# Third quarter of each expert's W2 in split fp16 halves, and relu outputs cast to high halves by ScalarE

**Profile.** How to read it: one execution, slowest core, us unless ns; L and a number is a source line. 1 busy time by engine, 2 the same in 40 slices (tenths; PEclk the granted TensorE clock), 3 DMA queues, 4 the chain that set the end, 5 groups by cost and what they waited for, 6 DMA issues and landing times.

```text
span 806.1 us, 19497 instructions
## 1 busy us (share of the span) xinstructions
PE 764.1 (95%) x7747; PEld 513.2 (64%) x7763; DVE 559.9 (69%) x1251; ACT 393.2 (49%) x648; POOL 147.1 (18%) x377
## 2 busy tenths in 40 slices
PE   6998999999999999988789999999999999999994
PEld 4556665666566665655547777766677776667772
DVE  4476667766666667666779777757777977777780
ACT  3434333343344333334327766456766676676660
POOL 1254332233233332111110000010111111011110
PEclk9999999999999999999999999999999999999998
DMA  8999866666667666755249999959999999999920
GB/s 324 400 414 415 303 227 213 253 231 204 231 244 253 215 215 208 298 203 202 90 156 366 369 392 380 379 178 361 371 371 374 381 385 368 391 365 371 376 101 13
DMA packets 45910, 233.60 MB, mean 290 GB/s; under 512 B 9028, under 2 KB 9284, under 8 KB 21264
## 3 DMA queue, kind: packets, MB, share of 16 engines
q1 hardware_dynamic: 38848, 216.04, 71.5%
q0 software_dynamic: 5120, 13.16, 4.2%
q10 hardware_dynamic: 1872, 3.41, 1.1%
HBM read 219.44 MB, written 16.84 MB: 293 GB/s over the span
## 4 chain that ended last, share of the span: by engine, by line
PE 82%; DVE 7%; DMA 5%; ACT 2%; issue 2%; POOL 1%; another core or an unknown queue 0%; SPq 0%; DVEq 0%; POOLq 0%; ACTq 0%
PE out_fc_ps L722 14%; PE u_att_ps L628 7%; PE q_routing_ps L505 6%; PE scores_ps L535 6%; PE q_routing_ps L506 5%; PE q_routing_ps L507 5%; PE out_fc_ps L505 5%; PE out_fc_ps L507 5%; PE out_fc_ps L506 5%; PE k_self_scores_ps L507 4%; PE k_self_scores_ps L506 4%; PE k_self_scores_ps L505 4%; DMA x_to_add<-x 3%; PE transposes_a_ps L514 2%; PE transposes_b_ps L514 2%
## 5 line engine op out<-in xcount | busy, mean ns | idle before, releaser
L900 DVE SCALAR_TENSOR_TENSOR ions_then_split_chunks<-raw_weights,ions_then_split_chunks 128x2048 f16<-128x2048 f32 x64 | 145.2, 2286 | 54.7 <-ACT ions_then_split_chunks L857 54.3
L857 ACT ACTIVATE ions_then_split_chunks<-raw_weights 128x2048 f16<-128x2048 f32 x64 | 120.3, 1935 | 0.0
L505 PE MATMUL q_routing_ps<-ctions_then_expert_tiles,ions_then_split_chunks 128*128 128x128 f16 x512 | 88.1, 220 | 0.2 <-DVE ctions_then_expert_tiles L898 0.2
L506 PE MATMUL q_routing_ps<-ctions_then_expert_tiles,ions_then_split_chunks 128*128 128x128 f16 x512 | 88.1, 220 | 0.0
L507 PE MATMUL q_routing_ps<-ctions_then_expert_tiles,ions_then_split_chunks 128*128 128x128 f16 x512 | 88.1, 220 | 0.0
L1270 POOL DMA_INDIRECT out<-ctions_then_expert_tiles x16 | 28.6, 1786 | 276.5 <-DVE ctions_then_expert_tiles L1194 220.1
L900 DVE SCALAR_TENSOR_TENSOR text_then_split_chunks<-ntext_then_raw_weights,text_then_split_chunks 128x2048 f16<-128x2048 f32 x32 | 72.8, 2287 | 7.1 <-ACT text_then_split_chunks L857 7.1
L876 ACT ACTIVATE ctions_then_expert_tiles<-q_routing_ps,ctions_then_expert_tiles 128x128 f32<-128x128 f32 x128 | 37.3, 397 | 75.4 <-PE q_routing_ps L507 75.4
L876 ACT ACTIVATE ctions_then_expert_tiles<-k_self_scores_ps,ctions_then_expert_tiles 128x128 f32<-128x128 f32 x128 | 36.8, 382 | 52.8 <-PE k_self_scores_ps L507 52.8
L857 ACT ACTIVATE text_then_split_chunks<-ntext_then_raw_weights 128x2048 f16<-128x2048 f32 x32 | 61.3, 1934 | 0.0
L722 PE MATMUL out_fc_ps<-ntext_then_raw_weights,ctions_then_expert_tiles 128*128 128x512 f32 x128 | 56.3, 592 | 0.0
(11 more groups left out here) (222 smaller groups left out, 2167.1 us busy)
## 6 DMA issues: line engine op xcount, KB each, us to landing
raw_weights<-w SPq DMA_DIRECT2D x64, 1024.0 KB, 7.2
ntext_then_raw_weights<-w SPq DMA_DIRECT2D x48, 1024.0 KB, 7.3
ntext_then_raw_weights<-ctx_tr SPq DMA_DIRECT2D x16, 1024.0 KB, 7.0
ntext_then_raw_weights<-ctx SPq DMA_DIRECT2D x16, 1024.0 KB, 9.0
text_then_split_chunks<-ctx_tr SPq DMA_DIRECT2D x16, 1024.0 KB, 7.1
text_then_split_chunks<-ctx SPq DMA_DIRECT2D x16, 1024.0 KB, 8.6
text_then_split_chunks<-w SPq DMA_DIRECT2D x16, 1024.0 KB, 9.9
x_to_add<-x SPq DMA_DIRECT2D x17, 256.0 KB, 2.6
```

The costliest lines, as they stand in the source:

```text
L505: pe.matmul(out_ps, left[0], right[0], start=first, stop=False)
L506: pe.matmul(out_ps, left[0], right[1], start=False, stop=False)
L857: act.activation(w_split[kk][:, 0], raw[kk], ACT.Copy, scale=WS).then_inc(w_hi[kk], 1)
L900: dve.scalar_tensor_tensor(out=dst, in0=src, scalar=scale, in1=high, op0=ALU.mult, op1=ALU.subtract).then_inc(done, 1)
```

**Starting point.**

| what | value |
|---|---|
| time, median of 3 runs | 811.43 us (811.23 to 813.32) |
| the profiled execution's own time | 808.12 us |
| its span, first to last instruction | 806.1 us |
| busy share of the span: TensorE, VectorE, ScalarE, GpSimd | 95%, 69%, 49%, 18% |
| stretch 600 to 650 us: busy us of TensorE, VectorE, ScalarE | 50.00, 37.31, 34.43 |
| the same stretch: granted clock, DMA share, GB/s | 1.00, 0.98, 381 |

**Computes.**

```python
# x: 2048 tokens of 512; E = 16 experts, cap = 128 tokens each, hidden width 2048
idx = argmax(softmax(xf @ Wg + bg)); gate = max(softmax(...))
buf = zeros((E, cap, d)).at[idx, pos].add(xf)
h = relu(einsum('ecd,edh->ech', buf, W1) + b1[:, None, :])
y = einsum('ech,ehd->ecd', h, W2) + b2[:, None, :]
out = x + y[idx, pos] * gate
```

**Change tried.** The third quarter of W2 (chunk 6) is split like the first two; only the last quarter stays in fp32. Chunk 6 loses its two native buffers and gets a raw one and a split one in their place. The high half of three hidden blocks is made by ScalarE, where VectorE made that of two. The third block uses the first pair of halves again, and its halves are made after the fourth relu. VectorE waits for the output of the expert before last ahead of normalising rows.

```diff
-NATIVE = (6, 7)
+NATIVE = (7,)
 SPLIT = [kk for kk in range(CHUNKS) if kk not in NATIVE]
...
-                        pe.wait_ge(h_lo, 2 * e + hb + 1)
+                        pe.wait_ge(h_lo, 3 * e + hb + 1)
...
-                            mm = three(y_ps[:, :], both(hid_split[hb], cols(c)), both(w, c, A),
+                            mm = three(y_ps[:, :], both(hid_split[hb % 2], cols(c)), both(w, c, A),
                                        False, hb == HB - 1 and c == C - 1)
...
+            def hid_hi(hb, e):
+
+                act.wait_ge(h_relu, 4 * e + hb + 1)
+                act.activation(hid_split[hb % 2][:, 0], hid[hb % 2], ACT.Copy).then_inc(h_hi, 1)
+
...
-                        if native:
-                            after(act, h_lo, 2 * e + hb - 1)
+                        if hb != 1:
+                            after(act, h_lo, 3 * e + max(hb - 1, 0))
...
                         r.then_inc(h_relu, 1)
+                    if kk == 4:
+                        hid_hi(2, e)
+                    elif which == 1 and hb < 2:
+                        hid_hi(hb, e)
...
                 after(dve, e_tr, e)
+                after(dve, y_out, e - 1)
...
-                    if which == 1 and hb < 2:
-                        dve.wait_ge(h_relu, 4 * e + hb + 1)
-                        dve.tensor_copy(hid_split[hb][:, 0], hid[hb % 2]).then_inc(h_hi, 1)
-                        lo(hid_split[hb][:, 1], hid[hb % 2], hid_split[hb][:, 0], h_hi, 2 * e + hb + 1, h_lo)
+                    if kk in (0, 1, 4):
+                        hb = kk if kk < 2 else 2
+                        lo(hid_split[hb % 2][:, 1], hid[hb % 2], hid_split[hb % 2][:, 0], h_hi, 3 * e + hb + 1, h_lo)
```

**After the run.** New time over old: 1.0031, so close to no change.

The changed kernel is slower by 0.3%: 813.19 us against 811.50 us (medians of 20 runs each), ratio 1.0031, 95% interval 1.0015 to 1.0046. The prediction was 804 us, in a range of 797 to 814, with 0.70 on faster and 0.18 on slower. The time lies in that range, but on the other side of the kernel before.

What follows compares the result with a forecast made beforehand. The prediction took TensorE to bound the expert stage: 0.89 us off each expert less a 0.5 us wait saves about 0.4 us, 6 to 7 us in all, giving 804 us, between 797 and 814.

Steps and rivals of the forecast that it cites:

- TensorE sets the pace, and a native chunk costs more than twelve fp16 matmuls: Expert stage: TensorE bounds; a 3.44 us native chunk becomes twelve fp16 matmuls of 2.55 us, 0.89 us less per expert.
- In the late experts the halves of the third block come a little late: Third quarter of W2: the third block's remainder ends about 0.5 us after TensorE has done the transposes ahead.
- The same saving for all 16 experts: Expert stage: about 0.4 us saved for each expert, 6 to 7 us in all, up to 14 without the wait.
- The sum: Each expert: 0.89 us off TensorE minus a 0.5 us wait gives about 0.4 us saved.
- The way to the other side: Third quarter of W2: late ScalarE and VectorE, or transfers, push the wait above 0.89 us; 1.2 us gives 816; slower 0.18.
- The transfers: Expert stage: 381 GB/s, to rise by 4%, with a native prefetch less, might make ScalarE and VectorE wait.
- ScalarE's casts: ScalarE, each expert: three casts of at most 0.61 us each, with one more split of 1.86 us, fit in the period.

**Why the prediction was wrong.**

The main cause: experts 0 to 3 split weights a whole expert ahead, so that a fourth split stood on VectorE ahead of the remainder (the low fp16 half of the third hidden block) that the third quarter of W2 now needs. TensorE waited 2.27 us there in each of them, and these four experts took 101.70 us in place of 93.68: 6.3 us by the longer period, 25.0 us in place of 23.42, and 1.7 us by a stretch at half clock behind one of the waits. That gave back the 7.12 us that the twelve others and the end of the kernel won. The waits alone would have left the two kernels about level; how often the half-clock stretch comes is not known, as one execution of the changed kernel was profiled. With the splits only four chunks ahead from the start, and nothing else altered, the changed kernel took 801.67 us, against 811.36 before.

- **TensorE sets the pace, and a native chunk costs more than twelve fp16 matmuls: right.** The estimate was 0.89 us off TensorE for each expert. With the third block's halves left out, the late period is 22.58 us against 23.42 before, 0.84 us less.
- **In the late experts the halves of the third block come a little late: right, and the size a little off.** The prediction put the wait at 0.5 us and the gain at 0.4 us for each expert. The period measured 22.84 us: 0.58 us gained, 0.26 us given back to the wait. Laying the rows of ScalarE and VectorE end to end over one period was a good way to find it.
- **The same saving for all 16 experts: wrong, and this is the step that failed.** The sum took one expert at 656 to 682 us of the kernel before and multiplied by 16. The rows it laid end to end had no split between the third and fourth relus. The function that chooses the chunk to split (`split_ahead`, eight chunks for turns 0 to 3 and four later) has one there in the first four experts. The sum would have had to lay the chain end to end twice, once for each lead. With the remainder put ahead of that split on VectorE, and nothing else altered, the kernel took 807.35 us in place of 813.19, and the first four periods fell to 24.18 us. What was left of the excess there was a wait of 0.97 us for the next expert's rows, whose remainder stands behind the splits too; with the lead of four chunks it was gone, and the periods were 22.58 to 22.81 us.
- **The way to the other side was named, with a price for all experts.** The prediction said that the kernel gets slower if the wait at the third quarter exceeds 0.89 us, by ScalarE and VectorE getting behind or by the transfers. The first of the two happened, in four experts: a wait of 2.27 us, of which the shorter chunk pays for 0.89 by the prediction's sum.
- **The transfers: no part in it.** Leaving out the third block's halves kept every load and gave 801.24 us; a lead of four chunks from the start, which frees the raw buffers later by the program, gave 801.67 us. The lost second buffer of chunk 6 shows in neither.
- **ScalarE's casts: a part of the cost, not the cause.** Back on VectorE they made the kernel 807.38 us, but experts 1 to 3 still took 24.15 us each, more than the 23.42 of before, with a wait of 1.41 us each. The fourth split (2.28 us) still stood on VectorE ahead of the third block's halves there. In expert 0 the wait even grew, to 3.15 us.
- **Not in the sum at all: the clock.** In expert 2 the half-speed stretch after the wait took another 1.7 us (26.69 us against 25.0 for its neighbours), in the one execution that was profiled. With the casts back on VectorE the same happened in expert 0, behind the wait of 3.15 us.

The Trainium skill, page "PSUM — Partial Sum Buffer", section "Engine vs sequencer instructions", says that the queues of ScalarE, VectorE and GpSimdE are strictly first in, first out. The trace agrees: VectorE's remainder had its high half at hand by 467.39 us, when ScalarE's cast ended, and still started at 469.40 us, when the split issued ahead of it was done.

**What to carry to other kernels.**

A saving on the engine that sets the pace moves the chain to the queues that feed it, so look at where each new small producer stands in the program order of its engine, behind which large operation. Where a loop has a start-up phase with another lead or another order, lay the chain end to end in that phase as well; a period from the middle of the trace does not speak for it. A small operation that the busiest engine waits for belongs ahead of a large one that is needed an expert later.

**What the runs showed of the hardware.**

TensorE's clock fell after one of four equal waits. Windows of the kernel after (us, busy times of TensorE's matmuls and weight loads, VectorE, ScalarE, GpSimd, then granted clock, DMA share, GB/s):

```profile
494.00:496.20 2.20, 0.97 (x5) 0.53 (x6) 2.20 (x3) 2.20 (x3) 0.00 (x0) 0.98 0.99 376
496.20:499.60 3.40, 3.40 (x10) 1.38 (x9) 3.40 (x3) 0.28 (x1) 0.00 (x0) 0.51 1.00 364
499.60:504.00 4.40, 4.40 (x29) 2.39 (x28) 3.22 (x7) 1.91 (x1) 0.00 (x0) 1.00 0.98 397
```

TensorE had been idle 2.27 us before 495.23 us; some 1 us after it had begun again the granted clock went to 0.51, the 1.2 GHz level, for about 3.4 us, and back to the full 2.4 GHz. The 128x512 fp16 matmuls then start 0.43 us apart in place of 0.22. The waits of the same 2.27 us in experts 0, 1 and 3 were followed by no such stretch. With the casts back on VectorE, the 3.15 us before 444.08 us in expert 0 were followed by one:

```profile
445.40:448.80 3.40, 3.40 (x9) 1.41 (x8) 3.40 (x3) 0.41 (x1) 0.00 (x0) 0.53 1.00 352
```

and the waits of 1.41 us in experts 1 to 3 were not. In the three other kernels the waits listed in these experts are at most 0.98 us, and between 428 and 790 us no 4 us had a granted clock below 0.97. That the wait brings the stretch about is what these few cases suggest; no run tests it alone. The Trainium skill, page "TensorE: Matmul & The Clock Gate", section "What's actually happening", has the half rate as the state of an engine that was idle; the trace agrees on the level, 0.51. So a wait of TensorE can come with a cost beyond its own length, here 1.7 us on top in one of four.
